# A causal attention kernel with its units' steps in another order on all engines

## The chip, the cores and the metric

One core of a Trainium2 chip runs the whole program. The metric is the device time of one execution in microseconds (us). Engines: PE (TensorE) multiplies matrices, DVE (VectorE) and ACT (ScalarE) read and write the matmul results, POOL (GpSimd) works on on-chip memory, SP (SyncE) issues most DMAs. Each engine runs its own instructions in program order; they meet only through semaphores.

## The reference

The input x has 8 sequences of 1024 rows with 256 columns. The attention has 16 heads of 16 columns; the result is x plus attention times the SiLU of a mixture of experts.

```python
xn = _layernorm(x)
q, k, v = heads(xn @ Wq), heads(xn @ Wk), heads(xn @ Wv)
q, k = rope(q), rope(k)
scores = einsum('bhqd,bhkd->bhqk', q, k) / sqrt(HD) + bias   # bias by distance
scores = where(causal, scores, -1e9)
s = softmax(scores) @ v, heads joined, @ Wo
g = silu(moe(xn))            # 8 experts, the best 2 of each row
return x + s * g
```

## The kernel before

The program has four stages: norms, router and scatter of the rows to the experts (to some 250 us of the profile); the experts' tiles (to some 690 us); the attention (to 1933 us); the last projection with the sum. The diff touches the attention, and the warm-up for it that runs between the last 36 expert tiles.

The attention is done in 32 units (`NU`), each of one sequence and a group of four heads. `plan(u)` (L665) writes one list of steps for unit u, and every engine walks that same list in `step` (PE L1005, DVE L1220, ACT L1340) and does its own part of each step. While unit u's own scores are made, the same list carries the work for later units: the row maxima of unit u+1 (38 steps, `MAXI`), the transposes of q and k of unit u+2 (2 steps, `QKT`), the projections of unit u+3 (4 steps, `PROJ`), and the end of unit u-1 (`last`, `back`, `norm`). The steps:

- A score *piece* S0 to S38 (`piece`, PE L967): up to 512 columns of scores of one key tile kt (128 keys) against queries, with queries as columns. If the piece starts at the diagonal, DVE adds the position bias (L1210); then ACT writes the exponential to `prob` (L1322) . `prob` holds two key tiles, so ACT's first exponential of key tile kt waits for the value products of key tile kt-2 (L1316).
- A value product *PV* (`pv`, PE L984, matmuls L993): exponentials times values of one key tile, summed in two PSUM banks that are used for nothing else (`o_ps`). It waits for all exponentials of its key tile. 12 a unit; the twelfth is the step `last` of the next unit's list. The first one of a unit waits until the unit before has been read out (`rs_ready`, `oc_ready`, L990).
- A *maximum* (`maxi`, PE L952, DVE L1162): scores again, now with keys as columns, for a query tile qt against its nearest keys ("near", up to 512) or the others ("far"). DVE takes the row maximum, for the near ones with the bias added in the same instruction. The first of the list waits for the stacks of q and k that SP loads (L955). Behind the last one DVE takes the maximum over all parts (L1190).
- *mT*: PE transposes the 32 maxima of each row (L965), DVE splits them into three bf16 parts (L1197 to L1204), SP loads the parts into the stack of q by three DMAs (`load_m`, L788). Piece S0 of the next unit waits for these DMAs (L975).
- *qkT* (PE L949): transposes of q and k; ACT copies them twice (L1304, L1305), POOL subtracts (L1443); *p1*: ACT's second copy (L1310), two of them, then POOL subtracts again (L1448). SP loads the stacks from the three parts (`load_stack`, L779).
- *proj* (PE L941): projections of two row tiles; ACT copies q and k (L1296) and v (L1297); POOL turns q and k by their positions (`rope`, L1417).
- *last*, *back*, *norm*: the twelfth value product of the unit before and ACT's copy of the sums (L1333); PE's eight transposes (L1002); DVE's reciprocal (L1218) and ACT's copy of the heads (L1338). POOL multiplies the two (`norm`, L1485), and SP stores the result.
- *gate*: ACT's tanh for the expert branch (L1329), between POOL's products (L1468).

POOL's order in a unit is fixed apart from this list (`body`, L1493): gather of expert rows, norm, split, gate, rope. SP's too (L799): store of the unit before, stack loads, loads of the maxima, the next sequence's input, store of the gate. The diff touches neither.

Pieces, maxima, qkT, proj and mT write to six PSUM banks in turn (`BANKS`, L485). `take` (PE L916) makes PE wait, ahead of each of them, until the item six places earlier in this turn has been freed: a piece by its exponential, a maximum by DVE, qkT and proj by ACT's second copy, mT by DVE.

The order before: `OWN` (L640) lists pieces and value products key tile by key tile, `MAX_AT` and its neighbours (L652) say ahead of which of these steps each ring item stands. At the unit's start it reads: two maxima, last, three maxima, back, norm, S0, S1, ... Written with the change's letters (below) the unit before is

```
mmLmmmBNssmsmmssmssmssmsmtsmsvsmmmtvsssmmxsppsmsmmvsmvsmsmxssmmvsmmgvsmsmsmmsvsvsmmxsmsmvssmxsmvsTsvs
```

where the maxima stand in order of qt.

Of the kernel before, what the change touches and what calls it, by code (L numbers as in the profile page):

```python
# [28 lines left out]
B, S, D = 8, 1024, 256  # L29
# [3 lines left out]
T = S // P  # L33
# [3 lines left out]
NU = B * NG  # L37
# [431 lines left out]
def phase_c(nc, x, cst, out, att, ffn, group, frow_dram, xT_dram, ctx_dram, slots_dram, dl_dram, unused, xs, ys, tab, gate_dram):  # L469
# [4 lines left out]
    with ExitStack() as ctx:  # L474
# [119 lines left out]
        def max_items():  # L594

            out = []
            for qt in range(T):
                last = (qt + 1) * P
                near = min(last, 512)
                per = 512 // near  # L600
                for h0 in range(0, G, per):
                    out.append(("near", qt, h0, per, last - near, near))
                far = last - near
                if far:
                    per = 512 // far if far <= 256 else 1
                    for h0 in range(0, G, per):
                        out.append(("far", qt, h0, per, 0, far))
            return out

        MAXI = max_items()  # L610
        NMAX = len(MAXI)
        PROJ = [("proj", p) for p in range(T // 2)]
        QKT = [("qkT", c) for c in range(2)]

        def pieces_of(kt):

            rest_ = S - kt * P
            per = max(1, 256 // rest_ if rest_ < 256 else 512 // rest_)
            out = []
            for h in range(0, G, per):  # L620
                out.append((kt, h, per, 0, min(rest_, 512)))
                if rest_ - 512 > 256:
                    out.append((kt, h, 1, 512, rest_))
            if 0 < rest_ - 512 <= 256:
                per = 512 // (rest_ - 512)
                out += [(kt, h, per, 512, rest_) for h in range(0, G, per)]
            return out

        PIECES = [p for kt in range(T) for p in pieces_of(kt)]
        NP = len(PIECES)  # L630
# [3 lines left out]
        PV = [(kt, max(kt * P, c), c + 512) for kt in range(T) for c in (0, 512) if kt * P < c + 512]  # L634
        NPV = len(PV)
# [1 line left out]

        OWN = []  # L640
        for kt in range(T):
            here = [("piece", q, p) for q, p in enumerate(PIECES) if p[0] == kt]
            late = [("pv", *p) for p in PV if p[0] == kt - 1]
            for n, st in enumerate(here):
                OWN.append(st)
                if n >= len(here) // 2 - 1:
                    OWN += late[:1]
                    late = late[1:]

        MAX_AT = (0, 0, 0, 0, 0, 2, 3, 3, 5, 7, 9, 10, 11, 14, 14, 14, 18, 18, 20, 21, 21, 23, 25, 26,  # L652
                  28, 28, 30, 30, 32, 33, 34, 34, 39, 39, 40, 41, 44, 45)
        QKT_AT = (10, 14)
        PROJ_AT = (18, 26, 39, 44)
        MT_AT = 47
        P1_AT = 19
        GATE_AT = 30


        END_AT = (2, 5, 7)
        START = -3
        assert len(MAX_AT) == NMAX

        def plan(u):  # L665

            todo = []
            if u < NU - 1:
                todo += [*zip(MAX_AT, MAXI), (MT_AT, ("mT",))]
            if u < NU - 2:  # L670
                todo += [*zip(QKT_AT, QKT)]
            if u < NU - 3:
                todo += [*zip(PROJ_AT, PROJ)]
            out = []
            for n in range(len(OWN) + 1):
                here = [("ring", it) for at, it in todo if at == n]
                if n == 0 and u >= 1:
                    ring_here = len(here)
                    for at, step in reversed([*zip(END_AT, ("last", "back", "norm"))]):
                        here.insert(min(at, ring_here), (step,))  # L680
                out += here
                if n == P1_AT and u < NU - 2:
                    out += [("p1", 0), ("p1", 1)]
                if n == GATE_AT:
                    out.append(("gate",))
                out += OWN[n:n + 1]
            return out

        TAIL = 36
        TB = NX - TAIL  # L690
# [4 lines left out]
        fill += [(at, -1, ("ring", it)) for at, it in zip((13, 14), QKT)]  # L695
        fill += sorted([(14 + n * 17 // NMAX, -1, ("ring", it)) for n, it in enumerate(MAXI)]
                       + [(at, -1, ("ring", it)) for at, it in zip((15, 17, 19, 21), PROJ)]
                       + [(17, -1, ("p1", c)) for c in range(2)], key=lambda st: st[0])
        fill += [(32, -1, ("ring", ("mT",)))]
        fill_sp = [(10, -2, ("stack", 0)), (12, -2, ("stack", 1)), (14, -2, ("stack", 2)),  # L700
                   (19, -1, ("stack", 0)), (21, -1, ("stack", 1)), (23, -1, ("stack", 2)), (35, -1, ("m",))]
        plans = {u: plan(u) for u in range(NU)}
        plans.update({u: [st for _, w, st in fill if w == u] for u in range(START, 0)})
        ring_seq = [(u, st[1]) for u in range(START, NU) for st in plans[u] if st[0] == "ring"]
# [8 lines left out]
        for banks, units in ((FILL_BANKS, range(START, 0)), (BANKS, range(NU))):  # L713
            n = 0
# [198 lines left out]
        def _(pe):  # L913
            M = nc.tensor

            def take(u, kind, n):  # L916
# [14 lines left out]
                else:  # L931
                    pe.wait_ge(max_done, (w + 1) * NMAX + MAXI.index(it) + 1)

# [18 lines left out]
            def maxi(u, i, j, it, bank):  # L952

                if it == MAXI[0]:
                    pe.wait_ge(stack_loaded, u * (16 * NSTACK) + 16 * NSTACK)  # L955
# [165 lines left out]
        def _(v):  # L1121
# [40 lines left out]
            def maxi(u, j, it, bank):  # L1162
# [23 lines left out]
                ins.then_inc(max_done, 1)  # L1186
                if it == MAXI[-1]:
                    v.wait_ge(max_done, u * NMAX + NMAX)
# [472 lines left out]
```

## Time and profile before

| | |
|---|---|
| runs of the kernel | 2015.89, 2022.38, 2022.74 us; median 2022.38 us |
| the profiled execution | 2016.5 us, span 2014.7 us |
| busy share of the span | PE 85%, DVE 74%, ACT 52%, POOL 44% |
| granted TensorE clock, mean | 0.942 of full speed |

Times in the rows below are from the start of the span. A row of the timeline gives start, duration, engine, line, operation, output from input; in brackets stands how long the engine had been idle before it, and what ended that. "PEld" is the loading of weights, which overlaps PE.

### The profile page before, as it was taken

Reading aid. Unit: us, or ns where it says so; the run is one execution under the profiler, and the core shown is the slowest. Engines: PE = TensorE matmul, PEld = TensorE weight load, DVE = VectorE, ACT = ScalarE, POOL = GpSimd, SP = SyncE. Lnnn points to the kernel's source line nnn. Section 1 sums busy time; section 2 is a strip of 40 time slices with the busy share of each in tenths; the row PEclk is TensorE's granted clock in tenths of the full one; section 3 lists DMA queues with packets and bytes.
Section 4 is the critical chain, followed back from the end, with each engine's and each line's share of the span. In section 5 each row is a group of like instructions: output and inputs, shape, how many; then the busy total and the mean of one; then the engine's idle time right before and its main releaser. Section 6 shows DMA issues by size and latency. Waiting matters only on the chain.

```text
span 2014.7 us, 34416 instructions
## 1 busy us (share of the span) xinstructions
PE 1716.4 (85%) x10133; PEld 922.3 (46%) x10133; DVE 1487.5 (74%) x4709; ACT 1056.5 (52%) x2307; POOL 892.9 (44%) x886
## 2 busy tenths in 40 slices
PE   4342499999999998998999889989988998998888
PEld 3342266666666444444444444434444443443266
DVE  5556133333346799999989998899999899999756
ACT  1010133333342466776676676667667666766642
POOL 2776500000121266566556655665665556565200
PEclk9555699999999999999899999999999999999999
DMA  5776333332244343453454345344434534453389
GB/s 182 254 276 216 121 108 108 108 107 87 79 100 95 73 82 67 71 97 54 75 92 67 61 91 82 54 90 74 71 55 95 81 57 91 69 75 64 102 263 352
DMA packets 191739, 218.91 MB, mean 109 GB/s; under 512 B 60567, under 2 KB 154010, under 8 KB 189516
## 3 DMA queue, kind: packets, MB, share of 16 engines
q1 hardware_dynamic: 178892, 182.68, 40.7%
q0 software_dynamic: 12672, 34.10, 5.1%
q8 instruction: 86, 1.41, 0.3%
q14 instruction: 89, 0.73, 0.1%
HBM read 95.70 MB, written 76.69 MB: 86 GB/s over the span
## 4 chain that ended last, share of the span: by engine, by line
PE 57%; DVE 17%; ACT 8%; issue 3%; DMA 1%; SPq 1%; ACTq 0%; DVEq 0%
PE c_ps L1041 11%; PE c_ps L993 10%; PE c_ps L941 8%; PE c_ps L959 8%; PE c_ps L980 8%; ACT at_prob L1322 6%; DVE c_ps L1210 6%; DVE c_ps L1180 5%; PE c_ps L1059 5%; DVE c_mp L1185 3%; PE c_ps L1109 2%; DVE c_mp L1180 2%; ACT c_part L1310 2%; PE c_ps L949 1%; PE c_ps L1033 1%
## 5 line engine op out<-in xcount | busy, mean ns | idle before, releaser
L1322 ACT ACTIVATE at_prob<-c_ps 128x512 f32<-128x512 f32 (+2 forms) x1248 | 647.3, 568 | 244.1 <-DVE c_ps L1210 201.6
L1210 DVE TENSOR_TENSOR c_ps<-c_ps,att_bias 128x240 f32<-128x240 f32 (+2 forms) x896 | 381.2, 439 | 83.7 <-PE c_ps L980 76.1
L1180 DVE CUSTOM_DVE_ANT_1 c_ps<-c_ps,att_biasT 128x512 f32<-128x512 f32 x600 | 408.1, 707 | 26.0 <-PE c_ps L959 23.3
L993 PE MATMUL c_ps<-at_prob,c_vst 128*32 128x512 f32 (+3 forms) x3072 | 328.6, 500 | 46.7 <-ACT at_prob L1322 46.6
L980 PE MATMUL c_ps<-at_qst,at_kst 99*128 99x512 bf16 (+3 forms) x1152 | 318.8, 334 | 23.1 <-ACT at_prob L1322 19.0
L959 PE MATMUL c_ps<-at_kst,at_qst 96*128 96x512 bf16 (+3 forms) x1152 | 298.8, 332 | 20.7 <-ACT at_prob L1322 16.0
L1041 PE MATMUL c_ps<-ffn_wgu,ffn_xT 128*128 x544 | 260.2, 601 | 2.4 <-ACT ffn_xT L1363 1.8
L1429 POOL TENSOR_TENSOR c_ra<-c_qkf,att_cos 128x512 f32<-128x512 f32 x64 | 81.4, 1272 | 398.5 <-ACT c_qkf L1296 398.4
L1236 DVE SCALAR_TENSOR_TENSOR ffn_th<-ffn_th,c_ps 128x256 f32<-128x256 f32 x136 | 57.3, 421 | 255.2 <-ACT ffn_th L1369 255.2
L980 PEld LDWEIGHTS c_ps<-at_qst,at_kst 99*128 99x128 bf16 x1152 | 99.7, 98 | 270.9 <-issue 97.7
L1185 DVE TENSOR_REDUCE c_mp<-c_ps 128x1 f32<-128x384 f32 (+3 forms) x352 | 217.4, 633 | 0.0
L941 PE MATMUL c_ps<-att_wqkv,att_xT 128*128 128x192 f32 x1024 | 187.0, 325 | 0.0
L941 PEld LDWEIGHTS c_ps<-att_wqkv,att_xT 128*128 128x128 f32 x1024 | 173.2, 189 | 13.2
L1180 DVE CUSTOM_DVE_ANT_0 c_ps<-c_ps,att_biasT 128x256 f32<-128x256 f32 (+2 forms) x424 | 164.1, 431 | 8.7 <-PE c_ps L959 7.8
L240 POOL DMA_INDIRECT queue_x<-at_xn,a_slot x128 | 125.2, 978 | 83.0 <-issue 40.9
L959 PEld LDWEIGHTS c_ps<-at_kst,at_qst 96*128 96x128 bf16 x1152 | 102.9, 98 | 120.2 <-ACT at_prob L1322 52.0
L1443 POOL TENSOR_TENSOR c_rest<-c_rest,c_part 128x512 f32<-128x512 f32 x64 | 74.0, 1156 | 177.8 <-ACT c_rest L1305 177.8
L1463 POOL DMA_INDIRECT at_y<-tiles_y,c_row_now x128 | 123.4, 964 | 59.6 <-issue 34.4
L1369 ACT ACTIVATE ffn_th<-c_ps 128x256 f32<-128x256 f32 x136 | 52.1, 383 | 184.7 <-PE c_ps L1041 184.6
L1180 DVE DVE_READ_ACCUMULATOR2_ANT c_mp<- 128x1 f32 x1024 | 143.9, 141 | 0.0
L1059 PE MATMUL c_ps<-ffn_wd,ffn_hT 128*128 x544 | 140.2, 380 | 1.4 <-DVE ffn_y L1247 0.9
L993 PEld LDWEIGHTS c_ps<-at_prob,c_vst 128*32 128x32 f32 x3072 | 60.7, 108 | 157.7 <-ACT at_prob L1322 97.7
(146 smaller groups left out, 2401.1 us busy)
## 6 DMA issues: line engine op xcount, KB each, us to landing
at_qst<-c_part SPq DMA_DIRECT2D x144, 128.0 KB, 4.4
at_kst<-c_part SPq DMA_DIRECT2D x144, 128.0 KB, 5.8
ffn_x<-queue_x SPq DMA_DIRECT2D x136, 128.0 KB, 2.0
tiles_y<-ffn_y SPq DMA_DIRECT2D x136, 128.0 KB, 1.7
at_xb<-in_x SPq DMA_DIRECT2D x8, 1024.0 KB, 6.0
xT<-a_xT SPq DMA_DIRECT2D x8, 1024.0 KB, 11.8
att_xT<-xT SPq DMA_DIRECT2D x8, 1024.0 KB, 5.7
gate<-at_z SPq DMA_DIRECT2D x32, 256.0 KB, 2.4
```

The lines of the kernel that those rows point to most:

```text
L240: nc.gpsimd.indirect_dma_start(xs[:, :], bass.IndirectOffsetOnAxis(ap=slot[:, j, c * T + t:c * T + t + 1], axis=0), xn[:, j, t, :], None). ...
L941: ins = M.matmul(bank[:, t * 256:t * 256 + 3 * G * HD], xT[:, k, (2 * p + t) * P:(2 * p + t + 1) * P], wqkv[:, k, j, :], start=(k == 0), s ...
L959: ins = M.matmul(bank[:, c:c + keys], qst[j % NG][0:KROWS, h, qt * P:(qt + 1) * P], kst[j % NG][0:KROWS, h, k0:k0 + keys], start=True, sto ...
L980: ins = M.matmul(st_ps[:, at:at + e - c], kst[j][0:KROWS + MROWS, h, kt * P:(kt + 1) * P], qst[j][0:KROWS + MROWS, h, kt * P + c:kt * P + ...
L993: ins = M.matmul(o_ps[32 * h:32 * h + 32, c0:c1], vst[:, g, kt, h, :], prob[:, (kt * G + h) % PS, c0 - kt * P:c1 - kt * P], start=(kt == 0 ...
L1041: ins = M.matmul(gu_ps[:, j % 2, :], fxT[:, j % 2, k, :], wgu[:, bass.ds(e, 1), k, :].rearrange("p o n -> p (o n)"), start=(k == 0), stop= ...
L1059: ins = M.matmul(y_ps, fhT[:, j % 2, k, :], wd[:, bass.ds(e, 1), k, :].rearrange("p o n -> p (o n)"), start=(k == 0), stop=(k == KD - 1))
L1180: ins = V.tensor_tensor_reduce(out=scores, in0=scores, in1=table, scale=1.0, scalar=LOWEST, op0=ALU.add, op1=ALU.max, accum_out=out[:, h, ...
L1185: ins = V.tensor_reduce(out[:, :, 1], bank, AX.X, ALU.max)
L1210: V.tensor_tensor(near, near, bias[:, j * G + h:j * G + h + per, 0:w], ALU.add).then_inc(biased, 1)
L1322: nc.scalar.activation(prob[:, at:at + per, c:e], bank(u, "piece", q)[:, 0:per * (e - c)].rearrange("p (h k) -> p h k", h=per), ACT.Exp).t ...
L1463: nc.gpsimd.indirect_dma_start(y[:, c, t, :], None, ys[:, :], bass.IndirectOffsetOnAxis(ap=row_now[:, c, t:t + 1], axis=0)).then_inc(y_loa ...
```

## The change

The list of a unit is written out as a string, `UNIT`: s piece, v value product, m maximum, x projection, t transposes of q and k, p one second copy (before, the two were one step), g tanh, T transposed maxima, L last, B back, N norm. Each letter takes the next step of its kind. Pieces and value products keep their order among themselves, the maxima get a new one: `MAXI` is permuted, so near and far ones and different query tiles mix. Steps that a late unit lacks are left out of its list as before. Compared step by step, with the position in the list of 101:

| step | before | after |
|---|---|---|
| last / back / norm | 2 / 6 / 7 | 3 / 10 / 18 |
| S0 | 8, behind five maxima | 4, behind three |
| qkT | 25, 34 | 21, 30 |
| second copies p | 43, 44 | 38, 57 |
| first two value products | 29, 35 | 26, 36 |
| PV1a, PV1b (kt 1) | 50, 53 | 49, 55 |
| PV2a, PV2b | 63, 68 | 69, 72 |
| PV3a, PV3b; S31 | 77, 79; 84 | 84, 87; 86 |
| PV4; S35 | 88; 93 | 93; 92 |
| PV5, PV6; S37, S38 | 95, 99; 98, 100 | 99, 100; 97, 98 |
| proj | 41, 58, 83, 92 | 43, 63, 79, 96 |
| tanh | 67 | 73 |
| last maximum, mT | 94, 97 | 89, 95 |

Nothing else changes: not the sums done in a step, not POOL's and SP's orders, not the experts' tiles. The warm-up, which makes the maxima of unit 0 between the last expert tiles, takes them in the new order of `MAXI`.

```diff
--- before.py
+++ after.py
@@ -607,7 +607,7 @@
                         out.append(("far", qt, h0, per, 0, far))
             return out
-        MAXI = max_items()
+        MAXI = [max_items()[n] for n in (0, 5, 4, 3, 2, 1, 15, 19, 7, 21, 25, 9, 10, 8, 14, 11, 13, 20, 16, 6, 35, 31, 17, 29, 12, 23, 22, 28, 30, 34, 33, 27, 32, 24, 36, 26, 18, 37)]
         NMAX = len(MAXI)
         PROJ = [("proj", p) for p in range(T // 2)]
         QKT = [("qkT", c) for c in range(2)]
@@ -637,54 +637,25 @@
-        OWN = []
-        for kt in range(T):
-            here = [("piece", q, p) for q, p in enumerate(PIECES) if p[0] == kt]
-            late = [("pv", *p) for p in PV if p[0] == kt - 1]
-            for n, st in enumerate(here):
-                OWN.append(st)
-                if n >= len(here) // 2 - 1:
-                    OWN += late[:1]
-                    late = late[1:]
-
-
-
-        MAX_AT = (0, 0, 0, 0, 0, 2, 3, 3, 5, 7, 9, 10, 11, 14, 14, 14, 18, 18, 20, 21, 21, 23, 25, 26,
-                  28, 28, 30, 30, 32, 33, 34, 34, 39, 39, 40, 41, 44, 45)
-        QKT_AT = (10, 14)
-        PROJ_AT = (18, 26, 39, 44)
-        MT_AT = 47
-        P1_AT = 19
-        GATE_AT = 30
-
-
-        END_AT = (2, 5, 7)
+        UNIT = ('mmmL s sm sm sB sm s sm s '
+                'sNmmt smm svm smt sm smmv spmm smx '
+                'sm sm sv smm smv sp sm smmxm '
+                'sm smv smvg sm smmxm sm svm sv '
+                'sm s s sv sTx s svv ')
         START = -3
-        assert len(MAX_AT) == NMAX
+        assert all(UNIT.count(c) == n for c, n in (("s", NP), ("m", NMAX), ("v", NPV - 1), ("x", T // 2), ("t", 2)))
         def plan(u):
-            todo = []
-            if u < NU - 1:
-                todo += [*zip(MAX_AT, MAXI), (MT_AT, ("mT",))]
-            if u < NU - 2:
-                todo += [*zip(QKT_AT, QKT)]
-            if u < NU - 3:
-                todo += [*zip(PROJ_AT, PROJ)]
-            out = []
-            for n in range(len(OWN) + 1):
-                here = [("ring", it) for at, it in todo if at == n]
-                if n == 0 and u >= 1:
-                    ring_here = len(here)
-                    for at, step in reversed([*zip(END_AT, ("last", "back", "norm"))]):
-                        here.insert(min(at, ring_here), (step,))
-                out += here
-                if n == P1_AT and u < NU - 2:
-                    out += [("p1", 0), ("p1", 1)]
-                if n == GATE_AT:
-                    out.append(("gate",))
-                out += OWN[n:n + 1]
-            return out
+            todo = {"s": iter([("piece", q, p) for q, p in enumerate(PIECES)]),
+                    "v": iter([("pv", *p) for p in PV]),
+                    "m": iter([("ring", it) for it in MAXI]), "T": iter([("ring", ("mT",))]),
+                    "x": iter([("ring", it) for it in PROJ]), "t": iter([("ring", it) for it in QKT]),
+                    "p": iter([("p1", c) for c in range(2)]), "g": iter([("gate",)]),
+                    "L": iter([("last",)]), "B": iter([("back",)]), "N": iter([("norm",)])}
+            absent = ("LBN" if u == 0 else "") + ("mT" if u >= NU - 1 else "") + ("tp" if u >= NU - 2 else "") \
+                + ("x" if u >= NU - 3 else "")
+            return [next(todo[c]) for c in UNIT.replace(" ", "") if c not in absent]
         TAIL = 36
         TB = NX - TAIL
```

## Rows read from the trace of the kernel before

**Rows 1.** The page: busy time, share of the span, instructions by engine.

```profile
PE 1716.4 (85%) x10133; PEld 922.3 (46%) x10133; DVE 1487.5 (74%) x4709; ACT 1056.5 (52%) x2307; POOL 892.9 (44%) x886
```

**Rows 2.** Busy time by stretch, one unit each; first and last of five.

```profile
core 0: us, PE busy (x) PEld busy (x) DVE busy (x) ACT busy (x) POOL busy (x), PEclk, DMA share, GB/s
1039.10:1078.30 39.20, 35.22 (x241) 16.45 (x241) 35.72 (x114) 27.25 (x57) 23.21 (x24) 1.00 0.48 95
...
1195.90:1235.10 39.20, 35.29 (x241) 16.39 (x241) 35.72 (x115) 27.26 (x57) 23.24 (x24) 1.00 0.50 95
```

**Rows 3.** DVE's L1204: count, duration in ns, first and last start.

```profile
L1204 DVE TENSOR_TENSOR c_mpart<-c_ps,c_mpart x10: 278/278/278, 719.7 to 1075.2; 32x128 bf16<-32x128 f32 x10
...
L1204 DVE TENSOR_TENSOR c_mpart<-c_ps,c_mpart x11: 278/278/279, 1507.5 to 1898.6; 32x128 bf16<-32x128 f32 x11
```

**Rows 4.** Groups by line over four units: busy us, mean ns.

```profile
L1322 ACT ACTIVATE at_prob<-c_ps 128x512 f32<-128x512 f32 x116 | 64.1, 601 | 19.8 <-DVE c_ps L1210 16.3 <-PE c_ps L980 2.4
L980 PE MATMUL c_ps<-at_qst,at_kst 99*128 99x512 bf16 x72 | 25.7, 384 | 3.2 <-ACT at_prob L1322 2.9
L941 PE MATMUL c_ps<-att_wqkv,att_xT 128*128 128x192 f32 x128 | 23.4, 325 | 0.0
```

**Rows 5.** Timeline of DVE, a maximum, a bias and a maximum in a row.

```profile
1043.67 0.69 DVE L1180 CUSTOM_DVE_ANT_1 c_ps<-c_ps,att_biasT 128x512 f32<-128x512 f32 x1
...
1044.28 0.45 DVE L1210 TENSOR_TENSOR c_ps<-c_ps,att_bias 128x240 f32<-128x240 f32 x1
1044.63 0.69 DVE L1180 CUSTOM_DVE_ANT_1 c_ps<-c_ps,att_biasT 128x512 f32<-128x512 f32 x1
```

**Rows 6.** Timeline of DVE, one unit: the rows with a wait ahead.

```profile
1048.34 0.42 DVE L1210 TENSOR_TENSOR c_ps<-c_ps,att_bias 128x240 f32<-128x240 f32 x1 [0.39 <-PE c_ps L980]
...
1050.92 0.42 DVE L1210 TENSOR_TENSOR c_ps<-c_ps,att_bias 128x240 f32<-128x240 f32 x1 [0.27 <-PE c_ps L980]
...
1053.04 0.73 DVE L1210 TENSOR_TENSOR c_ps<-c_ps,att_bias 128x240 f32<-128x240 f32 x2 [0.18 <-PE c_ps L980]
...
1057.84 0.70 DVE L1180 CUSTOM_DVE_ANT_1 c_ps<-c_ps,att_biasT 128x512 f32<-128x512 f32 x1 [0.99 <-PE c_ps L959]
...
1059.65 0.73 DVE L1210 TENSOR_TENSOR c_ps<-c_ps,att_bias 128x240 f32<-128x240 f32 x2 [0.41 <-PE c_ps L980]
...
1066.58 0.42 DVE L1210 TENSOR_TENSOR c_ps<-c_ps,att_bias 128x240 f32<-128x240 f32 x1 [0.16 <-PE c_ps L980]
...
1072.25 0.67 DVE L1210 TENSOR_TENSOR c_ps<-c_ps,att_bias 128x480 f32<-128x480 f32 x1 [0.58 <-PE c_ps L980]
```

**Rows 7.** Timeline of ACT and PE ahead of the longest of these waits.

```profile
1054.04 1.13 ACT L1310 CAST c_part<-c_rest 128x512 bf16<-128x512 f32 x2
...
1055.72 0.39 PE L959 MATMUL c_ps<-c_kst,c_qst 96*128 96x256 bf16 x2 [0.53 <-ACT at_prob L1322]
...
1056.05 1.07 PE L993 MATMUL c_ps<-at_prob,c_vst 128*32 128x512 f32 x8
```

**Rows 8.** Timeline of ACT at the start of a unit.

```profile
1038.12 1.01 ACT L1333 COPY at_oT<-c_ps 128x1024 f32<-128x1024 f32 x1 [0.55 <-PE c_ps L993]
...
1041.07 0.58 ACT L1338 COPY at_oc<-c_ps 128x512 f32<-128x512 f32 x1 [1.94 <-DVE c_rs L1218]
```

**Rows 9.** Timeline from the last maximum part to S0, an undisturbed unit and another.

```profile
1035.99 0.28 DVE L1204 TENSOR_TENSOR c_mpart<-c_ps,c_mpart 32x128 bf16<-32x128 f32 x1
...
1036.29 1.82 SPq L791 DMA_DIRECT2D at_qst<-c_mpart  x3
...
1040.11 0.60 PE L980 MATMUL c_ps<-at_qst,at_kst 99*128 99x512 bf16 x2
...
1703.72 3.13 SPq L791 DMA_DIRECT2D c_qst<-c_mpart  x3
...
1708.88 0.39 PE L980 MATMUL c_ps<-c_qst,c_kst 99*128 99x512 bf16 x1 [1.18 <-DMA c_qst<-c_mpart]
```

## The prediction

> **What bounds the kernel now.** I read the page's busy times first: PE looks like the bound with 85% of the span, and DVE has 74% [rows 1]. That average hides the stage that the diff touches, so the second view is the busy time by stretch. In five stretches of 39.2 us, one attention unit each, DVE is busy 35.7 us and idle 3.5 us, PE shows 35.2 and ACT 27.2 [rows 2]. The units repeat every 39.1 to 39.5 us, judged by the last maximum part of each unit [rows 3]; I take 39.2. A busy PE is not a full PE: a score matmul is listed with 384 ns [rows 4] but the next one follows after 0.22 us, and by such start distances PE has some 32 us of work in a unit. So **DVE is the bound of a unit**: no order can bring it under 35.7 us, and the only thing to win is its idle 3.5 us.
>
> Where do these 3.5 us lie? The timeline of DVE alone shows seven waits in one unit, 0.39 + 0.27 + 0.18 + 0.99 + 0.41 + 0.16 + 0.58 = 2.98 us [rows 6]; the rest is gaps of about a tenth of a microsecond. All seven end on PE, and each time PE has just done a step that gives DVE nothing: a value product or a projection. The longest shows the mechanism. ACT does both second copies in a row, 1.13 us; the exponentials behind them come late; PE waits 0.53 us for the bank that such an exponential frees, then does a value product of 1.07 us, and DVE has nothing left [rows 7]. At the unit's start ACT copies the sums (1.01 us) and then sits 1.94 us until the reciprocal is there [rows 8], with the new unit's exponentials queued behind it.
>
> The rule that ties this together is in the kernel: scores and ring items take six banks in turn, so PE can issue an item only when the sixth before it has been freed, by DVE for a maximum, by ACT for a score piece. DVE's queue is therefore at most some five items, 2.4 to 2.6 us by the pitches below, and an order is good where that queue outlasts the chain on PE.
>
> **The change, part by part.** Nothing is added or removed: the same 39 pieces, 38 maxima, 12 value products, 4 projections. So DVE's 35.7 us stay. What moves is counted against DVE's queue. My prices: a bias 0.36 us and a maximum of 512 keys 0.61 us by start distances [rows 5]; a maximum over 384 far keys 0.50; an exponential 0.60 long [rows 4] and started 0.48 after its bias; a value product of 512 columns 1.0; a projection 1.30 (8 matmuls, 1.46 listed until the last one's end); a score matmul gives DVE its work 0.42 after its start.
>
> *Start of the unit.* The last value product now stands behind three maxima, the way back behind S3, and the reciprocal and head copy behind S8. ACT's 1.94 us wait [rows 8] goes, since the way back is long done when ACT asks. PE's transposes (about 1 us) now run while DVE has S2 and a double maximum queued (0.36 + 0.77); S4 behind them comes about 0.2 us late. POOL's normalisation, the store on SP's queue that waits for it, and the stack loads behind that store move some 4 us later; POOL then splits the first half at about the same time as before, because the first transposes of q and k were what it waited for. The first value product asks for the head copy, which ACT ends right behind S8's exponential, a little before PE gets there. I cost this at 0.2 us.
>
> *First half.* Walking the ring from S0 to S18 with these prices, PE arrives 0.3 to 0.5 us before DVE at the closest places (the maxima behind the first value product and behind the second transposes). The two second copies now stand apart, at 0.57 us each, and no exponential waits for both. No idle here.
>
> *Second half.* Four races decide, each between DVE's five queued items and a chain on PE from the same release:
> - S22 behind the value product PV1b: queue 2.44 (S18, S19, two maxima, one far maximum), chain 2.35.
> - the far maximum behind the second projection: queue 2.55, chain 0.2 + 0.22 + 1.30 + 0.42 + 0.14 = 2.3.
> - S27 behind PV2b: queue 2.55, chain 2.6.
> - the far maximum behind the third projection: queue 2.44, chain 2.6.
>
> They come out near a tie. The same kind of sum for the longest wait of before gives 0.9 where the trace has 0.99, so I add 0.1 to each: 0.4 us in all. Bounds: nothing, or 1.2 us if each costs what the seven waits cost on average (0.4 less a tenth).
>
> *End of the unit.* This is the expensive part. The last maximum now stands ahead of S33, so the transposed maxima wait for nothing; but behind DVE's last part of them stand only S37 and S38 (0.9), the diagonal maximum (0.96) and two maxima of 384 keys (1.08): 2.94 us. Then S0 is due, and S0 needs the three small loads of the maxima. SP issues them in 1.82 us right behind DVE, and S0 starts 4.1 us after that part's start [rows 9]. How long they need is seen where one issue was slow: S0, waiting for the DMA, starts 2.03 us after the last issue's end [rows 9]. So S0 can start 1.82 + 2.03 = 3.85 us after the part's end and DVE gets it at 4.27; DVE idles 4.27 - 2.94 = **1.33 us**. Before, five maxima and the same two pieces lay there (0.9 + 0.96 + 2 x 0.77 + 2 x 0.54 = 4.5 us) and hid it. Below, the wait is zero if the loads land right behind their issue (1.82 + 0.42 is under 2.94); the undisturbed unit cannot exclude it, because S0 there may have waited for the way back. I take 1.33, the only row where the wait itself is seen. The value products PV5 and PV6 now stand right ahead of the first maximum and delay it by about 0.2; that lies inside the same 1.33.
>
> *Other queues.* POOL's last split now follows the second copy at its later place; its gate products then end about 0.3 us before ACT's tanh asks for them. If they are late, ACT stands still, but the bank behind it is not needed for another microsecond. The stack loads still end some 7 us before the next unit's maxima. The warm-up uses the same new order of maxima over the same tiles: nothing, as their sum is equal. Units 0 and 31, which lack some steps, I leave out.
>
> **Sum.** Idle per unit: 1.33 + 0.2 + 0.4 = 1.95 us in place of 3.5, so 1.55 us less, times 30 units = 46 us. The profiled execution took 2016.5 us (span 2014.7): 2016.5 - 46 = 1970. That execution lies near the lowest of the three runs, 5.9 us under their median of 2022.4; I forecast 1972 for the median. With the bounds, idle of 0.1 to 2.8 us, the saving is 21 to 102 us.
>
> A rule that speaks against the change: seven gaps at the same places of every unit [rows 6] are a pattern. The Trainium skill, Perfetto Trace Analysis, Identifying Performance Opportunities, says that the same gap repeating on the engine that should be saturated can mean too little PSUM for the next tile. An order of steps adds no bank, and by that rule the time would stay where it is; it is the second rival.
>
> **The rivals.**
> - *The loads hide after all.* They land sooner than in the unit with the slow issue, or DVE comes later to S0. Idle is then 0.6 to 0.7 us a unit, 2.8 x 30 = 84 us saved: 1932. For it: the loads are 8 KB each, and PE's S0 starts in the same instant in which the way back ends. Against it: the measured 2.03 us.
> - *The banks bind and the gaps only move.* Each race is lost by what was won elsewhere: idle 3.2 to 3.8 us, within 10 us of 2016.5. For it: PE did wait for a bank ahead of the longest gap [rows 7]. Against it: that wait came from ACT's two copies in a row, which are parted. Here belongs as well that the new order keeps DVE's idle share by a step that I overlooked.
> - *The tail holds ACT: slower.* The exponentials of S31, S35 and S37 wait for the value products PV3b, PV4 and PV5, because their buffer is reused; these now stand one to two places behind the pieces on PE, before they stood ahead. If PE comes late there, ACT stands for 1.0 + 1.0 + 0.85 us and DVE with it: 2.85 + 1.33 + 0.3 = 4.5 us against 3.5, that is 1.0 x 30 = 30 us slower, 2046. It decides from the point at which such a product ends later than DVE's bias of that piece plus 0.1; in my walk it ends 0.3 to 1 us earlier.
>
> **How the numbers follow.** The forecast case (21 to 80 us saved) has 0.60, the hidden loads 0.16, a small gain of 10 to 20 us 0.05, moved gaps 0.13, the held tail 0.06. About 0.5%, 10 us, is what a measurement can tell from no change. Faster by more: 0.60 + 0.16 + 0.05 = 0.81; same 0.13; slower 0.06. The range reaches down over the hidden loads to 1925 and up to 2003; outside are the moved gaps, the tail and a little below.
>
> **What would show it.** Right: units 37.5 to 37.9 us apart by the last maximum part, DVE busy still 35.7; no wait of ACT for the reciprocal at the unit's start; S0 waiting for the loads in nearly every unit, with some 1.3 us of idle DVE ahead of S0's bias; only small waits behind PV1b, the projections and PV2b. Wrong: units under 36.6 us (loads hidden), over 38.9 (gaps moved), ACT waiting for value products at S31, S35 or S37 (tail), POOL's gate product releasing ACT, or a change outside the attention units of more than 5 us.

## The result, and the profile after

The changed kernel takes 1931.34 us (median of 4 runs, 1929.16 to 1935.88) against 2020.41 us for the kernel before beside it (4 runs, 2015.89 to 2022.74): ratio 0.9566, 95% interval 0.9546 to 0.9586, 89 us less. That lies in the forecast range, 41 us under the forecast of 1972. The profiled execution took 1930.91 us, its span is 1929.1 us: 85.6 us less than the profiled execution of before. Of the runs below one, the 1964 us with the permutation alone undone, fell into a slower state, and the ratio beside it is taken without it.

Busy time by stretch, first over 30 units (from the transposed maxima of unit 0 to those of unit 30), then over one of the shorter units. The kernel after:

```profile
core 0: us, PE busy (x) PEld busy (x) DVE busy (x) ACT busy (x) POOL busy (x), PEclk, DMA share, GB/s
713.90:1815.70 1101.80, 1032.96 (x7174) 502.25 (x7166) 1049.99 (x3392) 801.45 (x1659) 689.02 (x681) 0.98 0.43 79
1046.49:1082.36 35.87, 34.12 (x245) 16.83 (x241) 34.95 (x114) 26.91 (x56) 23.27 (x24) 1.00 0.43 75
```

The same 30 units of the kernel before, one unit of which is in [rows 2]:

```profile
720.00:1898.80 1178.80, 1060.66 (x7162) 488.20 (x7158) 1072.75 (x3390) 810.92 (x1658) 684.70 (x678) 0.99 0.43 74
```

The same DVE instructions (x3392 and x3390) now fill 95% of the stretch, where they filled 91%, and their busy time itself (rows that overlap count once) is 22.8 us less. What DVE waited for in these 30 units (total us, times, longest) stands in the view of waits. After:

```profile
DVE c_ps L1181 <- PE c_ps L951: 26.9, 38, 2.2
DVE c_ps L1151 <- PE c_ps L930: 19.2, 36, 1.0
DVE c_mp L1141 <- PE c_ps L930: 1.5, 5, 0.3
```

Before:

```profile
DVE c_ps L1210 <- PE c_ps L980: 58.8, 176, 0.9
DVE c_ps L1180 <- PE c_ps L959: 29.5, 32, 1.0
DVE c_rs L1218 <- PE c_ps L1002: 1.9, 5, 0.5
DVE c_mp L1170 <- PE c_ps L959: 1.0, 3, 0.3
```

Waits of DVE for a score piece fell from 176 to 38. The sums are 91.2 us before and 47.6 after, or 3.04 and 1.59 us a unit. So the 85.6 us of span divide up as follows:

| | us |
|---|---|
| DVE's listed waits in the 30 units, 91.2 - 47.6 | 43.6 |
| DVE's busy time in them, 1072.75 - 1049.99 | 22.8 |
| gaps too small for the view, (1178.80 - 1072.75 - 91.2) - (1101.80 - 1049.99 - 47.6) | 10.6 |
| ahead of 720.00, where the stretch now begins at 713.90 | 6.1 |
| behind it, 2014.7 - 1898.8 less 1929.1 - 1815.7 | 2.5 |

The end of a unit, where the forecast saw the one large idle time, in the timeline after (it answers to [rows 9]):

```profile
1045.95 1.28 PE L964 MATMUL c_ps<-at_prob,c_vst 128*32 128x384 f32 x16
...
1046.21 0.28 DVE L1175 TENSOR_TENSOR c_mpart<-c_ps,c_mpart 32x128 bf16<-32x128 f32 x1
...
1046.51 1.82 SPq L762 DMA_DIRECT2D c_qst<-c_mpart  x3
1046.92 0.66 ACT L1293 ACTIVATE at_prob<-c_ps 128x256 f32<-128x256 f32 x2 [0.49 <-PE c_ps L964]
...
1047.76 0.30 DVE L1151 CUSTOM_DVE_ANT_0 c_ps<-c_ps,att_biasT 128x128 f32<-128x128 f32 x1 [0.60 <-PE c_ps L930]
...
1048.23 0.33 DVE L1151 CUSTOM_DVE_ANT_0 c_ps<-c_ps,att_biasT 128x128 f32<-128x128 f32 x1
...
1048.48 0.33 DVE L1151 CUSTOM_DVE_ANT_0 c_ps<-c_ps,att_biasT 128x128 f32<-128x128 f32 x1
...
1049.69 0.60 PE L951 MATMUL c_ps<-c_qst,c_kst 99*128 99x512 bf16 x2 [1.45 <-DMA c_qst<-c_mpart]
...
1050.12 0.42 DVE L1181 TENSOR_TENSOR c_ps<-c_ps,att_bias 128x240 f32<-128x240 f32 x1 [0.17 <-PE c_ps L951]
```

S0 (PE L951) stands 1.45 us for the loads of the maxima, as the forecast said. But DVE idles before S0's bias only 0.17 us. Its other idle time lies earlier, 0.60 us ahead of the first maximum, because PE does PV5 and PV6 (the 16 matmuls of 1.28 us) first. These two are all the waits of DVE in this unit; none is left at the unit's start, behind PV1b, PV2b or a projection. The two rows of 0.33 us whose starts are 0.25 us apart show a second thing: listed durations of neighbours on DVE overlap.

Units are not all alike. The spacing by the last maximum part (x32: first and last start), after:

```profile
L1175 DVE TENSOR_TENSOR c_mpart<-c_ps,c_mpart x32: 278/278/278, 668.2 to 1815.5; 32x128 bf16<-32x128 f32 x32
```

That is 37.0 us on average with the first, longer unit; the plain ones take 35.9. The longest of the 30 looks like this at its start:

```profile
862.60 0.28 DVE L1175 TENSOR_TENSOR c_mpart<-c_ps,c_mpart 32x128 bf16<-32x128 f32 x1
...
862.91 1.81 SPq L762 DMA_DIRECT2D at_qst<-c_mpart  x3
...
867.84 1.03 PE L951 MATMUL c_ps<-at_qst,at_kst 99*128 99x512 bf16 x2 [3.21 <-DMA at_qst<-c_mpart]
868.49 0.41 DVE L1181 TENSOR_TENSOR c_ps<-c_ps,att_bias 128x240 f32<-128x240 f32 x1 [2.15 <-PE c_ps L951]
```

Here S0 starts 5.24 us behind the last part instead of 3.48, and DVE idles 2.15 us. The busy time by stretch behind it has the clock (PEclk, the figure behind POOL's):

```profile
866.00:868.00 2.00, 0.16 (x1) 0.13 (x2) 0.34 (x2) 0.00 (x0) 1.22 (x4) 0.79 0.82 271
868.00:870.00 2.00, 2.00 (x7) 0.91 (x6) 1.18 (x5) 1.00 (x2) 1.70 (x2) 0.50 0.94 357
870.00:872.00 2.00, 2.00 (x11) 1.74 (x10) 1.11 (x5) 1.17 (x3) 1.39 (x3) 0.50 0.54 155
872.00:874.00 2.00, 2.00 (x9) 1.05 (x8) 1.19 (x6) 0.90 (x2) 0.52 (x1) 0.50 0.42 123
874.00:876.00 2.00, 2.00 (x14) 1.04 (x12) 2.00 (x7) 1.74 (x5) 0.00 (x0) 1.00 0.00 0
```

PE was idle 3.21 us; then its granted clock is 0.50, the 1.2 GHz level, from 868 to 874, and the same two matmuls of S0 are listed with 1.03 us in place of 0.60. With PE full, DVE is busy only 1.1 to 1.2 us of every 2. So this late load cost twice: 2.0 us more of DVE's wait ahead of S0's bias (2.15 against 0.17), and another 2.0 us in which DVE idles from 868.5 to 874, up to the end of the half clock. The unit is 40.1 us long, a plain one 35.9.

### The profile page after: what moved, and what is told of

It reads as the page before. It is cut to its first block, busy times and chain, and to the rows that moved or that the text cites. A ratio compares the mean times of both kernels' runs of the same rounds, so it can differ in the third digit from the quotient of the medians.

```text
span 1929.1 us, 34416 instructions
## 1 busy us (share of the span) xinstructions
PE 1687.0 (87%) x10133; PEld 938.3 (49%) x10133; DVE 1462.9 (76%) x4709; ACT 1045.6 (54%) x2307; POOL 894.5 (46%) x886
## 4 chain that ended last, share of the span: by engine, by line
PE 61%; DVE 15%; DMA 5%; SPq 3%; issue 2%; ACT 2%; DVEq 0%
PE c_ps L1012 11%; PE c_ps L930 11%; PE c_ps L951 10%; PE c_ps L964 9%; PE c_ps L912 6%; DVE c_ps L1181 6%; PE c_ps L1030 6%; DVE c_ps L1151 4%; DMA at_qst<-c_mpart 3%; PE c_ps L1080 2%; SPq L762 2%; PE c_ps L920 2%; PE c_ps L1004 1%; PE c_ps L1022 1%; ACT at_prob L1293 1%
## 5 line engine op out<-in xcount | busy, mean ns | idle before, releaser
L1293 ACT ACTIVATE at_prob<-c_ps 128x512 f32<-128x512 f32 (+2 forms) x1248 | 655.2, 568 | 284.9 <-DVE c_ps L1181 255.3
L1181 DVE TENSOR_TENSOR c_ps<-c_ps,att_bias 128x240 f32<-128x240 f32 (+2 forms) x896 | 376.4, 439 | 43.9 <-PE c_ps L951 43.9
L1151 DVE CUSTOM_DVE_ANT_1 c_ps<-c_ps,att_biasT 128x512 f32<-128x512 f32 x600 | 404.0, 700 | 0.5 <-PE c_ps L930 0.5
L951 PE MATMUL c_ps<-at_qst,at_kst 99*128 99x512 bf16 (+3 forms) x1152 | 323.2, 335 | 48.0 <-DMA at_qst<-c_mpart 41.8
L964 PE MATMUL c_ps<-at_prob,c_vst 128*32 128x512 f32 (+3 forms) x3072 | 321.2, 497 | 4.8 <-ACT at_prob L1293 3.0
L930 PE MATMUL c_ps<-at_kst,at_qst 96*128 96x512 bf16 (+3 forms) x1152 | 308.2, 330 | 1.8 <-ACT c_rest L1276 0.8
L1156 DVE TENSOR_REDUCE c_mp<-c_ps 128x1 f32<-128x512 f32 (+3 forms) x352 | 222.4, 632 | 0.0
L951 PEld LDWEIGHTS c_ps<-at_qst,at_kst 99*128 99x128 bf16 x1152 | 99.4, 98 | 240.7 <-ACT at_prob L1293 85.5
L912 PEld LDWEIGHTS c_ps<-att_wqkv,att_xT 128*128 128x128 f32 x1024 | 168.6, 189 | 14.5 <-DVE c_mp L1151 5.0
L1419 POOL TENSOR_TENSOR c_part<-c_rest,c_part 128x512 bf16<-128x512 f32 x64 | 74.1, 1160 | 209.6 <-ACT c_part L1281 209.6
L1334 ACT COPY ffn_xT<-c_ps 128x256 f32<-128x256 f32 x136 | 50.8, 374 | 144.4 <-PE c_ps L1004 144.4
```

The costliest lines, as they stand in the source:

```text
L912: ins = M.matmul(bank[:, t * 256:t * 256 + 3 * G * HD], xT[:, k, (2 * p + t) * P:(2 * p + t + 1) * P], wqkv[:, k, j, :], start=(k == 0), s ...
L930: ins = M.matmul(bank[:, c:c + keys], qst[j % NG][0:KROWS, h, qt * P:(qt + 1) * P], kst[j % NG][0:KROWS, h, k0:k0 + keys], start=True, sto ...
L951: ins = M.matmul(st_ps[:, at:at + e - c], kst[j][0:KROWS + MROWS, h, kt * P:(kt + 1) * P], qst[j][0:KROWS + MROWS, h, kt * P + c:kt * P + ...
L964: ins = M.matmul(o_ps[32 * h:32 * h + 32, c0:c1], vst[:, g, kt, h, :], prob[:, (kt * G + h) % PS, c0 - kt * P:c1 - kt * P], start=(kt == 0 ...
L1151: ins = V.tensor_tensor_reduce(out=scores, in0=scores, in1=table, scale=1.0, scalar=LOWEST, op0=ALU.add, op1=ALU.max, accum_out=out[:, h, ...
L1156: ins = V.tensor_reduce(out[:, :, 1], bank, AX.X, ALU.max)
```

## The experiments

The theories, by the letters that the expectations use. **A**: what decides is what DVE has queued when PE does a step that gives DVE nothing. **B**: the new permutation of the maxima matters. **C**: the gain is in ACT's steps (its wait for the reciprocal, the paired copies). **D**: only the products' places right behind the pieces matter. **E**: in the new kernel S0's wait for the loads is what is left. **F**: it is not; the longer units come from something else, or PE's slack binds. Line numbers of these kernels are 4 lower than after's from the list on.

**The new list with one part undone.** First the permutation alone:

```diff
-        MAXI = [max_items()[n] for n in (0, 5, 4, 3, 2, 1, 15, 19, 7, 21, 25, 9, 10, 8, 14, 11, 13, 20, 16, 6, 35, 31, 17, 29, 12, 23, 22, 28, 30, 34, 33, 27, 32, 24, 36, 26, 18, 37)]
+        MAXI = max_items()
```

> The new list, with the maxima in their old order among themselves. Theory A (DVE's queue: the time is won where a step that gives DVE nothing finds five queued items on DVE, wherever they come from): the letters stay, near and far maxima differ by a tenth of a microsecond, so within 10 us of the kernel after (1931 us). Theory B (the permutation matters, since it spreads the short maxima to the places with little PE work ahead): 15 us or more over it.

Measured: 1942.76 us (1926.07 to 1964.08), ratio 0.959 [0.9517, 0.9662] from the three runs of 1926 to 1950. The interval holds the new kernel's 0.9566, and B's loss of 15 us or more isn't excluded by it (0.9662 is 19 us above). Nothing shows that the permutation matters, and at this spread nothing shows that it doesn't.

The way back ahead of S0 again, as before the change:

```diff
-        UNIT = ('mmmL s sm sm sB sm s sm s '
-                'sNmmt smm svm smt sm smmv spmm smx '
+        UNIT = ('mmLmBN s sm sm s sm s sm s '
+                'smmt smm svm smt sm smmv spmm smx '
```

> The new list, with last, back and norm together ahead of S0, as before. Theory A: S0 waits for the three loads anyway, 3.2 us behind the last maximum part, and PE's way back fits into that wait; at most 0.3 us a unit, so 1931 to 1941 us. Theory C (ACT's wait of 1.94 us for the reciprocal was the main loss of the unit's start): 1.0 to 1.9 us a unit, 1960 to 1990 us.

Measured: 1918.09 us (1913.41 to 1921.72), 0.9484 [0.946, 0.9508], that is 13 us faster than the new kernel and outside both expectations. With loads as late as here, spreading the way back cost time. Plain units are 36.1 us, 0.2 longer: DVE now waits in each for the transposes (0.4 us), and no longer for S0 (0.17). But PE has work while the loads travel; its waits for them (720 to 1800 us) are nearly gone, where the new kernel has 36.8 + 13.2 us in the same window:

```profile
PE c_ps L947 <- DMA at_qst<-c_mpart: 2.3, 3, 1.1
PE c_ps L947 <- DMA c_qst<-c_mpart: 1.2, 2, 0.6
```

So C's share in the reciprocal falls: ACT waits for it again (47.3 us in 30 times), and the kernel is faster.

Both second copies at the first one's place:

```diff
-                'sNmmt smm svm smt sm smmv spmm smx '
-                'sm sm sv smm smv sp sm smmxm '
+                'sNmmt smm svm smt sm smmv sppmm smx '
+                'sm sm sv smm smv s sm smmxm '
```

> The new list, with the two second copies in one place (that of the first). Theory A: one exponential comes 0.57 us later at a place with queued maxima: 0 to 0.3 us a unit, 1931 to 1941 us. Theory C (two copies in a row on ACT made the longest wait of before, 0.99 us): that wait is back, 0.6 to 1.0 us a unit, 1950 to 1962 us.

Measured: 1946.78 us (1944.83 to 1952.12), 0.9642 [0.9617, 0.9668]: 15 us more than the new kernel, so parting the copies is worth that much here, 0.5 us a unit. That lies between the bounds of A and of C: an ACT step counts for more than A had said and less than C.

The value products and projections put back to the piece behind which they stood, right behind it, and in a second version as the last step of that gap (the new list written without spaces):

```diff
-        UNIT = ('mmmLssmsmsBsmssmssNmmtsmmsvmsmtsmsmmvspmmsmxsmsmsvsmmsmvspsmsmmxmsmsmvsmvgsmsmmxmsmsvmsvsmsssvsTxssvv')
+        UNIT = ('mmmLssmsmsBsmssmssNmmtsmmsmsvmtsvmsmmspmmsxmsmsmsvsvmmsmsxpsmsvmmmsvmsmsmgsmsvmmmsvmsxmssvmssxsvsTsvs')
```

```diff
-        UNIT = ('mmmLssmsmsBsmssmssNmmtsmmsvmsmtsmsmmvspmmsmxsmsmsvsmmsmvspsmsmmxmsmsmvsmvgsmsmmxmsmsvmsvsmsssvsTxssvv')
+        UNIT = ('mmmLssmsmsBsmssmssNmmtsmmsmsmtvsmvsmmspmmsmxsmsmsvsmmvsmspxsmsmmmvsmvsmsmgsmsmmmvsmvsmxssmvssxsvsTsvs')
```

> The new list, with the value products and projections right behind the pieces at which they stood before; all else new. Theory A: they meet short queues again, most of the waits ahead of DVE come back: 1.0 to 2.0 us a unit, 1960 to 1990 us. Theory C (the gain lies in ACT's steps): within 10 us of 1931.

> The new list, with the value products and projections back between the pieces where they stood before, each now the last step ahead of the next piece, as it was before; all else new. Theory A (the queue on DVE ahead of a product decides): 1.0 to 2.5 us a unit over the kernel after, 1960 to 2010 us. Theory D (the loss with the products right behind the pieces came from that placement alone, not from these gaps): within 10 us of 1931.

Measured: 2147.6 us (2143.66 to 2149.32), 1.0623 [1.0596, 1.0649], and 2116.99 us (2112.06 to 2118.91), 1.0477 [1.0455, 1.05]. Both are slower than the kernel before, and by far more than A had said; D falls, since the place inside the gap doesn't mend it. The longest of PE's listed sums of waits (720 to 1800 us) is for the exponentials that a value product reads, first version:

```profile
PE c_ps L960 <- ACT at_prob L1289: 46.1, 69, 1.2
```

Second version:

```profile
PE c_ps L960 <- ACT at_prob L1289: 40.4, 52, 1.2
```

In the new kernel that wait is 0.6 us in 2 times, in the one before 33.5 in 55. A product asked for too early stops PE, and with it the pieces and maxima queued behind: DVE's wait for pieces is 99.6 us in the first version (and 66.8 for maxima), 138.1 in the second. That direction is A's. How 46 and 40 us of PE's wait grow into units 7.6 and 6.0 us longer (43.5 us in the first version and 41.9 in the second, in one unit each) is not shown; the granted clock is lower as well, 0.92 and 0.94 from 720 to 1800 us against 0.98 in the new kernel, and what share is the clock's is open.

**The end of the unit.** SP issues each load as soon as its part is written, in place of all three behind the last part; the list is the new kernel's:

```diff
-                sp.wait_ge(m_ready, u * 3 + 3)
                 for n in range(3):
+                    sp.wait_ge(m_ready, u * 3 + n + 1)
```

> The kernel after; SP issues each of the three loads of the maxima as soon as its own part is written, so the last issue ends some 0.9 us sooner. Theory E (what is left of the end of the unit is S0's wait for the loads, in the plain units 0.17 us of DVE and in the ten longer ones the rest): 0.3 to 0.8 us a unit less, 1907 to 1922 us. Theory F (the longer units come from something else than the loads): the 0.17 us alone, 1924 to 1931 us.

Measured: 1899.04 us (1894.95 to 1902.31), 0.941 [0.9392, 0.9428]: 32 us less than the new kernel, more than E's bounds. DVE's waits in 30 units, and busy times over them and in one unit:

```profile
DVE c_ps L1147 <- PE c_ps L926: 18.7, 33, 1.0
DVE c_ps L1177 <- PE c_ps L947: 4.7, 7, 1.3
DVE c_mp L1137 <- PE c_ps L926: 0.2, 1, 0.2
```

```profile
714.75:1783.90 1069.15, 1032.33 (x7174) 491.21 (x7166) 1041.35 (x3391) 797.21 (x1659) 688.01 (x681) 1.00 0.44 81
...
1036.21:1071.58 35.37, 34.57 (x245) 16.62 (x241) 34.63 (x114) 26.75 (x56) 23.23 (x24) 1.00 0.44 76
```

The wait for pieces fell by 22.2 us (26.9 to 4.7), the one for the first maximum stayed (19.2 to 18.7): the first was the loads', the second, by the timeline above, PV5's and PV6's. DVE's busy time fell by another 8.6 us with the same instructions. A plain unit gained 0.5 us (35.87 to 35.37), where E had counted the 0.17 us of wait alone; the other 0.3 is DVE's busy time. Over the 30 units PEclk is 1.00 where the new kernel has 0.98.

Two maxima fewer ahead of S0, and two more:

```diff
-        UNIT = ('mmmL s sm sm sB sm s sm s '
+        UNIT = ('mL ss mmm sm sB sm s sm s '
```

```diff
-        UNIT = ('mmmL s sm sm sB sm s sm s '
+        UNIT = ('mmmmmL s s s sB sm s sm s '
```

> The kernel after; only one maximum stands ahead of S0, the two of 384 keys behind S1. Theory E: 1.08 us less on DVE's queue while S0 waits for its loads, so 0.9 to 1.1 us a unit more: 1955 to 1968 us. Theory F: DVE catches up later in the unit, as PE has slack there: within 10 us of 1931.

> The kernel after; five maxima stand ahead of S0 as before (the next two moved up, S0 to S3 then follow one another). Theory E: the wait for the loads is hidden in nearly all units: 0.3 to 0.8 us a unit less, 1905 to 1922 us. Theory F, or a loss from four pieces in a row: 1926 to 1945 us.

Measured: 1974.18 us (1972.69 to 1981.93), 0.979 [0.9764, 0.9816], 43 us more; and 1943.47 us (1940.17 to 1950.29), 0.962 [0.9601, 0.9638], 12 us more. Two fewer take DVE's wait for pieces (720 to 1800 us) to 61.4 us, longest 2.8; that is E's direction, and larger. Two more don't help: PE waits a little less for the loads (39.8 us against 50.0, 720 to 1800 us), but DVE's wait for maxima is 25.9 us in 55 times, where the new kernel has 18.2 in 35 in the same window. The time lies in F's range; that the four pieces in a row cost it, since the maxima moved up are missing behind S0, fits these waits and was not tried by itself.

The two edits that each gained, together:

> The new list with the way back ahead of S0 (as in the run that moved it alone: 1918) and the loads issued one by one as their parts are written (alone: 1899). Theory E, the wait of S0 for the loads is what is left: both edits take away the same wait (3.5 us in total with the first, 20 with the second, 55 in the new kernel), so together they give no more than the better of them, 1897 to 1918, units 36.0 to 36.2 us apart. Rival: the two gains are separate and add up, 1931 - 13 - 32 = 1886 or less.

Measured: 1914.1 us (1910.02 to 1915.03), 0.9465 [0.9447, 0.9483]. They don't add up: with the way back ahead of S0 the early loads give 4 us, less than the intervals can tell apart, and the kernel is 15 us slower than with the early loads alone. Both take away the same wait, and the result lies in E's bounds; the way back ahead then has only its price left. A plain unit takes 36.1 us against 35.4 with the early loads alone, and in it DVE waits 0.4 us for the transposes:

```profile
DVE c_ps L1147 <- PE c_ps L926: 0.6, 1, 0.6
DVE c_rs L1185 <- PE c_ps L969: 0.4, 1, 0.4
```

The fastest version is thus the new list with the loads issued early, 1899 us.

**The old list with one part done.** Products and projections alone, maxima alone (with permutation and transposed maxima), and the way back, second copies, transposes and gate alone; in the change's letters:

```
products  mmLmmmBNssmsmmssmssmssmsmtsvmssmmmtsvssmmxsppsmsmmvsmsmvsmssmxmsmmgsmvsvmsmmsxssmvmsmvsmssmsmvsTxssvv
maxima    mmLmBNssmsmssmssmssmmstmmsmsmvstvmsmmsmmsmxsppmsmsvsvmmsmsxsmsmmvmsgvmsmsmsmsmmvmsvmsxmssvmssxsvsTsvs
the rest  mmLmmmssmsmmsBsmssmssNmtsmsmsvtsmmmvsspsmmxssmsmmvsmvsmsmxpssmmvsmmvsmsmgsmmsvsvsmmxsmsmvssmxsmvsTsvs
```

> The old list of steps, in which only the value products and the projections stand at their new places (in each gap between two pieces, ahead of as many maxima as in the new list). Theory A, what decides is what DVE has queued when PE does such a step, so that places of products and of maxima fit only each other: like the two runs that put the products back, slower than the kernel before, 2040 to 2150, with DVE's waits for score pieces and maxima at 4 us a unit or more. Rival, the products' new places are good by themselves: 1945 to 1990.

> The old list, in which only the maxima (new places, new permutation) and the transposed maxima behind them are moved; the way back stays ahead of S0, with two maxima and the last product ahead of it and none behind. Theory A: as misfitting as the products alone, 2040 to 2150. Rival, the maxima's new spread is what brings the gain: 1945 to 1990.

> The old list, in which only the way back, the normalisation, the second copies, the transposes of q and k and the gate are at their new places; five maxima stay ahead of S0. From the runs on the new list, where the copies at one place cost 15 us and the way back ahead of S0 gave 13, theory A expects little in sum: 1995 to 2030. Theory C, the gain lies in ACT's steps: 1975 or less.

| moved alone | us (runs) | ratio |
|---|---|---|
| products, projections | 2018.45 (2014.26 to 2026.28) | 0.9986 [0.9969, 1.0004] |
| maxima | 2102.88 (2101.48 to 2105.35) | 1.041 [1.0391, 1.0429] |
| the rest | 2035.24 (2032.96 to 2041.32) | 1.0067 [1.005, 1.0084] |
| all three (the change) | 1931.34 | 0.9566 [0.9546, 0.9586] |

No part gains alone; multiplied, the three would make 1.047. The maxima alone are A's case. The third is 5 us above A's upper end, and not C's. For the products both expectations miss: nothing changes. DVE's waits (720 to 1800 us) say why:

```profile
DVE c_ps L1147 <- PE c_ps L926: 78.2, 86, 2.1
DVE c_ps L1177 <- PE c_ps L947: 13.2, 65, 0.4
DVE c_mp L1152 <- PE c_ps L926: 9.7, 27, 0.6
```

The waits for pieces, 55.9 us in the same window of the kernel before, are down to 13.2, and PE's wait for a product's exponentials is off its list; but the waits for maxima rose from 27.3 to 78.2. The gaps moved from the pieces to the maxima, and their sum is no smaller. With the maxima alone, PE waits 53.5 us in 76 times for exponentials ahead of products. So the two parts need each other, as the runs with the products put back (2117 and 2148 us) say too. The reading that fits these waits: the products go to where the exponentials are done, and the maxima to where DVE's queue must outlast the products. Products and maxima moved together, with all of the rest as before, were not run; the runs that undo one piece of the rest stay at 1918 and 1947 us.

## Why the prediction was right or wrong

**What bounds the kernel** held: DVE bounds a unit, most of what is won is its idle time (43.6 + 10.6 = 54.2 of the 85.6 us), and it lay behind PE's steps that give DVE nothing. That products and maxima must fit each other, queue against chain, is what the runs with parts undone and alone say; theory A named it, but seldom had the size. Of its eight forecasts only the one for the maxima alone holds, the one for the permutation is open, and the second copies, a step of ACT, are worth 15 us.

**The step that failed** is "no order can bring it under 35.7", with "So DVE's 35.7 us stay". The same 114 instructions are listed with 34.95 us in a plain unit after and 34.63 with the early loads. Adjacent rows overlap, as the two of 0.33 us at 0.25 show, and each wait taken away lets two more of them overlap. Added up row by row, the DVE instructions of the 30 units take 1365.4 us before and 1359.1 after; their overlap grew from 292.8 to 308.8 us, which is 16 of the 22.8 us. The Trainium skill, Perfetto Trace Analysis, DVE / Act Engine Instruction, says that such a row runs until the write is acknowledged. The trace fits that: the next row starts 0.08 us before the listed end; that this tail is the acknowledgement no run here shows. So busy time read from an order with seven waits is no floor. These 22.8 us the forecast had at nothing.

**The loads, 1.33 us.** The mechanism came as said (S0 waits for them in nearly every unit), the term was mis-sized. "1.82 + 2.03 = 3.85" behind the part's end took the 2.03 from a unit whose issue was slow, and there the landing was late too. In a plain unit S0 starts 1.36 us behind the last issue's end, which is 3.20 behind the part's end and 3.48 behind its start. The DMA view lists 1.9 us from issue to landing for these loads of 8 KB: the third issue, begun by an estimate 0.30 + 2/3 x 1.82 us behind the part's start, lands at 3.4. The Trainium skill, DMA: Bandwidth & Descriptors, Anatomy of one DMA, gives about 2.0 us fixed for a DMA that GpSimd issues. SP's loads here took 1.9, counted from the start of the issue and not from its end. And the delay by PV5 and PV6, "by about 0.2", is 0.60 us and comes first, so only 0.17 is left for the loads: 0.77 in all.

**The start of the unit (0.2) and the four races (0.4)** cost nothing in a plain unit; the lower bound was the case. But late loads at nine of 31 starts, which the forecast didn't have, cost 1.4 to 2.8 us of DVE's waits in eight units (a plain one has 0.77), 4.7 in unit 31, which has no maxima left, and in five of the eight the half clock. They are not new: in the kernel before S0 starts 5.1 to 5.5 us behind the last part in seven units and 4.12 in a plain one, and the forecast read its 2.03 us from one of these seven. With the small gaps, DVE idles (47.6 + 4.2) / 30 = 1.73 us a unit against 1.95 forecast, and the saving in idle time is 1.81 us a unit, 54.2 in all, against 1.55 and 46. That this mean came out near the forecast is luck, as its terms were all off. What was missed lies mostly in DVE's busy time and in the 8.6 us outside the 30 units. Of these, "Units 0 and 31, which lack some steps, I leave out" holds 5.4 us in unit 0: from one last part to the next 50.9 us before (668.8 to 719.7), 45.5 after (668.2 to 713.7).

**The rivals.** "The loads hide after all" gave 1932, but its condition isn't met: S0 waits, and the early loads still gained 32 us. Its number fits by luck, through the terms above. "The banks bind and the gaps only move" is not the change as a whole, but exactly what the products alone do. The same six banks served the new order, and DVE's waits fell from 91.2 to 47.6 us. The rule on consistent bubbles (the Trainium skill, Perfetto Trace Analysis, Identifying Performance Opportunities), as the prediction read it, would have kept the time; the trace disagrees. Of the held tail little is seen: ACT waits 0.49 us for a value product once a unit (the row at 1046.92), where the forecast priced 2.85 us.

**The signs named ahead**: units under 36.6 us were to mean hidden loads. They are 35.9 with loads not hidden, so that sign read the floor, not the loads. ACT's wait for the reciprocal, 60.5 us in 30 times before, is gone, as foretold; yet the run with the way back ahead of S0 brings most of it back and is faster, so the time did not hang on it.

## What to carry to other kernels

When steps of several engines share one ordered list, judge each place of a step that feeds the bounding engine nothing by that engine's queue against the chain, and move the steps that feed it together with those that don't: here no part alone gained anything. Put a product where its inputs are long done, and issue small loads on which the next block waits as soon as each part is written. Busy time read from an order with many waits is no lower bound.

## What the hardware showed besides

A late load cost more than its wait: after PE had stood 3.21 us, the granted clock was 0.50 for the six microseconds from 868 to 874. The length of the wait alone doesn't tell when that happens: behind the 1.44 us of a start with loads in time the clock was 0.51 from 756 to 758, and behind 2.97 us it was 1.00 from 1266 to 1274.

Of the 31 starts of units from 713 us on, S0 comes 3.48 to 3.73 us behind the last part in 21, 4.01 in one, and 4.14 to 5.24 in nine. In exactly these nine the DMA view between the part and S0 lists a packet on the queue q8 "instruction". In three of the other 22 it lists one or two of that kind on q14, and these are the latest three of the 22 (3.52, 3.73 and 4.01). The late one of above (from 862.8 to 868), and then a plain one (from 1046.4 to 1050):

```profile
q1 hardware_dynamic: 213, 0.59, 36.2%
q8 instruction: 1, 0.02, 1.8%
```

```profile
q1 hardware_dynamic: 313, 0.20, 17.7%
...
c_qst<-c_mpart SPq DMA_DIRECT2D x3, 8.0 KB, 1.9
```

With the early loads 6 of the 7 starts that have such a packet are late, one is not. That the packet causes the delay was not tried; what stands is that they come together. In five of the nine SP's three issues take 2.5 to 3.2 us instead of 1.8; in the other four one load lands 3.1 to 3.7 us behind its issue instead of 1.9.
